# Perceiver layer on one core: the last cross attention tile's transposed context loaded whole, half of the tile ahead of it, and loads reordered

## The chip, the cores and the metric

The kernel runs on one core of a Trainium2 chip. The metric is the device time of one execution in microseconds. Three timed runs of the kernel before took 1383.98, 1384.17 and 1385.71 us; the median is 1384.17 us. All names of lines (L1049 and so on) are lines of the kernel before.

## The reference, cut to what matters

The input x has 16 batches of 64 latents of width 1024, the context has 16 batches of 1601 rows of width 1024. All of it is float32.

```python
x = x + xattn(layernorm(x), ctx, ctx, conv_w, conv_b, gamma, beta)
#   energy = einsum('bcn,bmn->bcm', x1, ctx);  attn = softmax(energy)
#   attn  /= 1e-9 + attn.sum(over the 64 latents)
#   t      = x1 - (conv_w @ (attn @ ctx) + conv_b)
#   out    = x1 + relu(batch_norm(t over all batches and columns))
x = x + diff_attention(layernorm(x), Wq, Wk, Wv, Wo, lambdas, g)   # 64 positions, 8 heads
x = x + ternary_ffn(layernorm(x), W1, b1, W2, b2)                 # weights made ternary, output to 4 bits
```

The context enters twice. The energies contract over its 1024 columns, so they need it transposed, with the columns on the partitions. The weighted sum contracts over its 1601 rows, so it needs it as it lies in memory.

## The kernel before, in words

**Tiles.** Two batches make one tile of 128 latents, so there are NT = 8 tiles, numbered 0 to 7. A context of 1601 rows is cut into 13 row blocks of 128 (the last one has 65). For each tile the natural context goes to `ctx_sb`, 1 MB for each row block (both batches), 13 MB in all, in eight groups `N_GROUPS`: blocks 8, 9, 10, 11, 12 alone, then 0 to 3 together (4 MB), 4 and 5, and 6 and 7 (2 MB each).

**Three sources of transposed context.** The first 1024 rows (blocks 0 to 7) are also held transposed in memory, written by the host, and come as eight "chunks" of 128 columns, 1 MB each, into a ring of six slots, `ctxT` (load_T, L408 to L413). Chunk c is used by `chunk_energies` (L949). The last 577 rows (blocks 8 to 12) aren't in memory in that form: TensorE transposes them out of `ctx_sb` (`pair_transposes`, L967), ScalarE copies batch 0 and VectorE batch 1 out of PSUM into `stg` (L699 and L1450), and `pair_energies` (L987) multiplies from there. Tiles 4 to 7 do it in ten "pairs": eight wide ones, each for 128 columns and the 512 rows of blocks 8 to 11 (8 transposes), and two for the 65 rows of block 12, "the tail" (8 small transposes each).

**A tile on TensorE**, in the order of the loop at L1072: the first four chunks of the next tile's energies, `weights_T` (L1017: 13 products that transpose the softmax weights and apply the convolution), `weigh_ctx` (L1035: the weighted sum over 13 row blocks, 104 instructions), chunks 4 to 6 of the next tile, its first wide pairs, chunk 7, then the other pairs, with `put_x1T` (the transposed latents of the tile after) among them. Softmax runs on VectorE and ScalarE while the next tile's first four chunks are computed. The last tile has no next one: there TensorE waits for the softmax.

**Order of the loads.** All of them but x_t and the stores are issued by SyncE, in the order written out at L420 to L470, and each is held until its place is free: `ctxT_used` counts chunks that TensorE has used, `pv_done` counts the groups of `weigh_ctx` that are done (eight for a tile). What is issued later lies behind what was issued before in the same queue. ScalarE issues x_t and stores each tile's result t (x1s) to memory (`n_dram`, L693).

**After the cross attention.** SyncE loads the seven stored tiles back at once (`tok`, 3.5 MB, L463, held until all chunks are used and the seventh store has landed), the input x in two halves (`xo`, 2 MB each, L467, after the first of tile 7's eight groups) and Wv (`wv_sb`, 4 MB, L469, after the fifth). After the last group come the weight scans (`w_scan`, four buffers of 0.5 MB, L473). When tile 7's sum is done, VectorE ends the batch norm's statistics, ScalarE applies scale, shift and relu to `tok` tile by tile (L721, L730), VectorE adds it to x and normalises (`norm2`), TensorE transposes the result (L1099), ScalarE copies that to `x2T` (L741), and the value product L1108 runs over eight tiles. In ScalarE's order the relu of tile t + 2 stands ahead of the copies of tile t (L732 to L746). Between its norms VectorE reduces the weight scans (L1504), then prepares the head loop.

## Time and profile before

| what | value |
|---|---|
| median of three runs | 1384.17 us |
| the profiled execution, its own time | 1385.26 us |
| its span, first to last instruction | 1383.5 us |
| mean granted TensorE clock | 0.989 |
| TensorE busy | 1335.8 us (97%) |
| VectorE busy | 879.6 us (64%) |
| ScalarE busy | 495.2 us (36%) |
| queue q1 (SyncE's loads), share of 16 DMA engines | 68.3% |
| read from memory | 308.40 MB |

The page cuts the span into 40 slices of 34.6 us. TensorE shows 9 tenths or more in nearly all of them. The DMA engines show 9 tenths in the first thirteen slices, at some 420 GB/s, and less from there on: these thirteen slices are the cross attention. A granted clock of 1.00 is 2.4 GHz, one of 0.50 is 1.2 GHz. The profiled execution's time is 1.8 us longer than its span and 1.1 us longer than the median.

### The profile page before, as it was taken

Reading aid. Unit: us, or ns where it says so; the run is one execution under the profiler, and the core shown is the slowest. Engines: PE = TensorE matmul, PEld = TensorE weight load, DVE = VectorE, ACT = ScalarE, POOL = GpSimd, SP = SyncE. Lnnn points to the kernel's source line nnn. Section 1 sums busy time; section 2 is a strip of 40 time slices with the busy share of each in tenths; the row PEclk is TensorE's granted clock in tenths of the full one; section 3 lists DMA queues with packets and bytes.
Section 4 is the critical chain, followed back from the end, with each engine's and each line's share of the span. In section 5 each row is a group of like instructions: output and inputs, shape, how many; then the busy total and the mean of one; then the engine's idle time right before and its main releaser. Section 6 shows DMA issues by size and latency. Waiting matters only on the chain.

```text
span 1383.5 us, 17858 instructions
## 1 busy us (share of the span) xinstructions
PE 1335.8 (97%) x6850; PEld 649.8 (47%) x6850; DVE 879.6 (64%) x1509; ACT 495.2 (36%) x766; POOL 2.4 (0%) x10
## 2 busy tenths in 40 slices
PE   6999999999999879999999999999999999999994
PEld 4564646445454434444545455444444444444442
DVE  3242423314242288788889897665999997776974
ACT  1121302113021122116777775112545455544432
POOL 0000000000000000000000000000000000000000
PEclk9999999999999989999999999999999999999998
DMA  9999999999999677846565569341487776222254
GB/s 383 419 421 420 421 422 420 422 421 421 422 391 399 241 291 257 318 149 169 154 175 154 159 188 306 142 167 37 162 268 243 231 266 203 77 77 76 77 179 153
DMA packets 141044, 356.25 MB, mean 258 GB/s; under 512 B 63008, under 2 KB 89760, under 8 KB 115360
## 3 DMA queue, kind: packets, MB, share of 16 engines
q1 hardware_dynamic: 137792, 343.56, 68.3%
q10 hardware_dynamic: 3168, 11.54, 2.1%
q8 instruction: 56, 0.92, 0.3%
q14 instruction: 28, 0.23, 0.0%
HBM read 308.40 MB, written 46.66 MB: 257 GB/s over the span
## 4 chain that ended last, share of the span: by engine, by line
PE 61%; issue 16%; DVE 11%; ACT 6%; DMA 5%; DVEq 0%; POOLq 0%; POOL 0%
PE ps L1049 13%; PE ps L1310 9%; PE ps L1221 8%; PE ps L963 7%; PE ps L1270 6%; PE ps L1108 5%; PE ps L1001 4%; PE ps L980 2%; PE ps L983 2%; DMA ctxT<-in_ctxT 2%; DVE t_ring L1623 2%; PE ps L1031 2%; ACT w_buf L755 2%; ACT w_buf L753 1%; DMA w_scan<-in_w2t 1%
## 5 line engine op out<-in xcount | busy, mean ns | idle before, releaser
L1359 PE MATMUL ps<-t_half,hl 128*128 128x512 f16 x896 | 193.5, 379 | 0.0
L1049 PE MATMUL ps<-ctx_sb,attnT 128*64 128x512 f32 (+1 forms) x832 | 180.3, 593 | 0.0
L699 ACT ACTIVATE stg<-ps 128x512 f32<-128x512 f32 (+1 forms) x80 | 44.3, 554 | 342.4 <-PE ps L980 173.3
L1359 PEld LDWEIGHTS ps<-t_half,hl 128*128 128x128 f16 x896 | 87.5, 98 | 105.9
L963 PE MATMUL ps<-ctxT,x1T 128*64 128x512 f32 x512 | 115.4, 596 | 1.0 <-DMA ctxT<-in_ctxT 1.0
L873 ACT ACTIVATE hl<-hb,al 128x512 f16<-128x512 f32 x112 | 79.2, 720 | 97.5 <-PE ps L1359 83.8
L1108 PE MATMUL ps<-wv_sb,x2T 128*128 128x512 f32 x256 | 113.4, 602 | 0.0
L1049 PEld LDWEIGHTS ps<-ctx_sb,attnT 128*64 128x64 f32 (+1 forms) x832 | 59.0, 137 | 115.3 <-issue 107.9
L1849 DVE SCALAR_TENSOR_TENSOR hl<-hb,al,hl 128x512 f16<-128x512 f32 x112 | 81.9, 749 | 48.7 <-ACT hl L873 48.5
L1221 PE MATMUL ps<-wo_sb,oT 128*128 128x512 f32 x256 | 111.6, 593 | 0.3 <-ACT oT L779 0.3
L1450 DVE COPY stg<-ps 128x512 f32<-128x512 f32 (+1 forms) x80 | 50.9, 639 | 80.7 <-PE ps L983 42.0
L1425 DVE SCALAR_TENSOR_TENSOR x1s<-ps,sw,x1s 128x512 f32<-128x512 f32 x16 | 12.0, 751 | 138.3 <-PE ps L1049 138.3
L1154 PE MATMUL ps<-xs,tw 128*128 128x512 f32 x192 | 85.0, 593 | 0.0
L1504 DVE TENSOR_REDUCE wmx<-w_scan 128x1 f32<-128x1024 f32 x64 | 75.1, 1213 | 13.8 <-DMA w_scan<-in_w2t 7.6
L1108 PEld LDWEIGHTS ps<-wv_sb,x2T 128*128 128x128 f32 x256 | 48.9, 194 | 58.9 <-issue 58.9
L1221 PEld LDWEIGHTS ps<-wo_sb,oT 128*128 128x128 f32 x256 | 48.0, 190 | 57.5 <-issue 56.8
L1001 PE MATMUL ps<-stg,x1T 128*64 128x128 f32 (+2 forms) x896 | 71.5, 308 | 0.0
L963 PEld LDWEIGHTS ps<-ctxT,x1T 128*64 128x64 f32 x512 | 37.9, 137 | 63.9 <-issue 60.1
L1154 PEld LDWEIGHTS ps<-xs,tw 128*128 128x128 f32 x192 | 35.5, 190 | 43.0 <-issue 39.4
L1001 PEld LDWEIGHTS ps<-stg,x1T 128*64 128x64 f32 x896 | 43.7, 137 | 15.9 <-issue 11.6
L753 ACT ACTIVATE w_buf<-w_buf 128x1024 f32<-128x1024 f32 x32 | 33.8, 1055 | 33.6 <-DVE t_ring L1623 33.6
L1270 PE MATMUL ps<-x3l,pieces 128*128 128x512 f16 x192 | 45.4, 379 | 0.0
(217 smaller groups left out, 1822.7 us busy)
## 6 DMA issues: line engine op xcount, KB each, us to landing
ctxT<-in_ctxT SPq DMA_DIRECT2D x64, 1024.0 KB, 22.5
ctx_sb<-in_ctx SPq DMA_DIRECT2D x40, 1024.0 KB, 17.7
ctx_sb<-in_ctx SPq DMA_DIRECT2D x8, 4096.0 KB, 27.6
ctx_sb<-in_ctx SPq DMA_DIRECT2D x16, 2048.0 KB, 31.5
w_scan<-in_w1t SPq DMA_DIRECT2D x32, 512.0 KB, 6.0
w_buf<-in_w1t SPq DMA_DIRECT2D x32, 512.0 KB, 4.1
w_scan<-in_w2t SPq DMA_DIRECT2D x32, 512.0 KB, 5.3
w_buf<-in_w2t SPq DMA_DIRECT2D x32, 512.0 KB, 4.7
```

The costliest lines, as they stand in the source:

```text
L873: A(hl[:, r % RING, 0, :], hs(LEFT[m], k), ACT.Copy, scale=al[:, 3:4]).then_inc(hi_ready, 1)
L963: ins = mm(bank(ea + g, m1 - m0)[C * b:C * b + C, :], x1T[:, q % 2, c, C * b:C * b + C], ctxT[:, k % SLOTS, b, m0:m1], start=(c == 0), sto ...
L1001: ins = mm(out[C * b:C * b + C, :], x1T[:, p % 2, c, C * b:C * b + C], stg[:, e % 4, b, i * w:i * w + w], start=(c == 0), stop=(c == NC - 1))
L1049: ins = mm(bank(ea + hf)[C * b:C * b + C, :], attnT[0:w, slots[mt], C * b:C * b + C], ctx_sb[0:w, mt, b, hf * BANK:hf * BANK + BANK], star ...
L1108: ins = mm(bank(2 * (t % 2) + hf), x2T[:, c, t * P:t * P + P], wv_sb[:, c, hf * BANK:hf * BANK + BANK], start=(c == 0), stop=(c == NC - 1))
L1154: ins = mm(bank(b), right, left, start=(fresh and c == 0), stop=(c == 3), skip_group_check=not fresh)
L1221: ins = mm(bank(2 * (t % 2) + hf), oT[:, c, t * P:t * P + P], wo_sb[:, c, hf * BANK:hf * BANK + BANK], start=(c == 0), stop=(c == H - 1))
L1270: ins = mm(bank(b), left[c // 4][:, c % 4 * P:c % 4 * P + P], part[:, c, j * BANK:j * BANK + BANK], start=(c == 0 and n == 0), stop=(c == ...
L1310: ins = mm(bank(b), left[:, c * P:c * P + P], x3_factor(m, n)[:, c, :], start=(fresh and c == 0 and n == 0), stop=(c == 3 and n == 1), ski ...
L1359: ins = mm(bank(b), hl[:, r % RING, n, s * P:s * P + P], t_half[:, r % BRING, :], start=(fresh and k == 0 and n == 0), stop=(k == HK - 1 a ...
L1504: V.tensor_reduce(wmx[:, n // WT, n % WT:n % WT + 1], buf[:, n % 4, :], AX.X, ALU.max, apply_absolute_value=True).then_inc(scanned, 1)
L1849: V.scalar_tensor_tensor(hl[:, r % RING, 1, :], left(r // HK, r % HK), al[:, 3:4], hl[:, r % RING, 0, :], ALU.mult, ALU.subtract).then_inc ...
```

## The change

`LOADED = (0, 0, 0, 0, 0, 0, 4, 8)` says how many of the eight wide column groups of a tile come from memory in transposed form. The host writes two more arrays: `ctxW`, rows 1024 to 1535 of each tile transposed, in four pieces of 1 MB that hold two column groups each, and `ctxE`, the 65 tail rows of tile 7 transposed, in two pieces of 0.25 MB whose contiguous runs are 520 bytes long.

- Tile 6 loads column groups 0 to 3 as two more uses of the ring and transposes groups 4 to 7 and the tail as before: six pairs in place of ten.
- Tile 7 transposes nothing. Groups 0 to 3 are two more uses of the ring, groups 4 to 7 go to `stg` ("apart"), the tail to two new buffers where x_t and the idle half of x1T lie. These loads wait until tile 6's energies are done.
- On TensorE chunk 7 of both tiles follows chunk 6 directly. The products with the loaded columns are new functions and are as many as before.
- In tile 6 ScalarE computes the square root for tile 7's norm after pair 0 in place of pair 2, and VectorE makes x1 of tile 7 after pair 1 in place of pair 5.
- SyncE: during tile 5's weighted sum the first four chunks of tile 7 are issued ahead of tile 6's groups 5 to 7, in one row. Tile 7's natural context is issued in the order 5, 7, 0, 1, 2, 6, 3, 4, the first of them after the sixth group of tile 6's sum.
- The reload of the seven tiles is split: tiles 0 and 1 where it was, tiles 2 to 6 behind Wv. The second half of x goes behind these. ScalarE waits for both parts of `tok` ahead of the relu of tile 2.

```diff
+LOADED = (0,) * (NT - 2) + (4, NC)
+def slots_of_tile(p):
+    ring = [(p, "chunk", c) for c in range(NC)] + [(p, "wide", i) for i in range(min(LOADED[p] // 2, 2))]
+    return ring if p < NT - 1 else ring + [(p, "apart", i) for i in range(2)]
...
+        tails = [sb("tail0", [P, NC // 2, 2, TAIL], 168 * KB), sb("tail1", [P, NC // 2, 2, TAIL], 180 * KB)]
...
+            def load_apart():
+                sp.wait_ge(e_done, first_pair(NT - 1))
+                for i in range(2):
+                    sp.dma_start(slot((NT - 1, "apart", i)), ctxW_in[NT - 1, 2 + i]).then_inc(apart_got, 16)
+                for i in range(2):
+                    sp.dma_start(tails[i][:, :, :, :], ctxE_in[i]).then_inc(apart_got, 16)
...
                     load_T(p + 1, range(7, NC))
+                    load_T(p + 1, range(min(LOADED[p + 1] // 2, 2)), "wide")
+                    if p + 1 == NT - 1:
+                        load_apart()
+                        next_N((5, 7, 0, 1, 2, 6, 3, 4))
+                        break
                     next_N(range(0, 5))
...
-                    load_T(p + 2, range(0, 4 if p < 2 else 2))
+                    load_T(p + 2, range(0, 4 if p < 2 or LOADED[p + 1] else 2))
                 next_N(range(5, 6))
-                if p >= 2 and p + 2 < NT:
+                if p >= 2 and p + 2 < NT and not LOADED[p + 1]:
                     load_T(p + 2, range(2, 4))
...
-            sp.wait_ge(ctxT_used, NC * NT)
+            sp.wait_ge(ctxT_used, len(USES))
             sp.wait_ge(n_stored, 16 * (NT - 1))
-            sp.dma_start(tok[:, 0:NT - 1, :], n_dram[0:NT - 1].rearrange("t p n -> p t n")).then_inc(n_in, 16)
+            load_tok(0, 2)
             sp.wait_ge(pv_done, G * NT - 7)
-            for i in range(2):
-                h4 = slice(4 * i, 4 * i + 4)
-                sp.dma_start(xo[:, h4, :], x_v[h4].rearrange("t p n -> p t n")).then_inc(s_in[i], 16)
+            load_xo(0)
             sp.wait_ge(pv_done, G * NT - 3)
             sp.dma_start(wv_sb[:, :, :], wv.rearrange("(c p) n -> p c n", p=P)).then_inc(wv_in, 16)
+            load_tok(2, NT - 1)
+            load_xo(1)
...
-                    if e == 2 and p + 1 < NT:
+                    if e == (2 if not LOADED[p] else 0) and p + 1 < NT:
                         sqrt(p + 2, slice(0, 1))
...
                 A(rs[:, 1, 0:1], rs[:, 0, 0:1], ACT.Sqrt).then_inc(root_ready, 1)
+                if t == 0:
+                    act.wait_ge(n_in, 32)
                 if t + 2 < NT:
                     relu(t + 2)
...
+            def loaded_energies(p):
+                wides = [u for u in slots_of_tile(p) if u[1] != "chunk"]
+                for j, use in enumerate(wides):
+                    if use[1] == "apart":
+                        pe.wait_ge(apart_got, 64)
+                    else:
+                        k = RING_NO[use]
+                        pe.wait_ge(ctxT_got[k % SLOTS], 16 * (k // SLOTS) + 16)
+                    for i in range(2):
+                        c = 2 * j + i
+                        for b in range(2):
+                            ins = mm(bank(2)[C * b:C * b + C, :], x1T[:, p % 2, c, C * b:C * b + C], halves(use)[:, i, b, :],
+                                     start=(c == 0), stop=(c == NC - 1))
+                    ins.then_inc(ctxT_used, 1)
...
-                if p + 1 < NT:
+                if p + 1 < NT and LOADED[p + 1]:
+                    chunk_energies(p + 1, range(4, NC))
+                    if p == 5:
+                        loaded_energies(6)
+                        two(pair_transposes, 6, 0)
+                        two(pair_transposes, 6, 2)
+                        two(pair_energies, 6, 0)
+                        later_pairs(6)
+                    else:
+                        loaded_energies(7)
+                        tail_energies(7)
...
-                    if e == 5 and p + 1 < NT:
+                    if e == len(pairs(p)) - 5 and p + 1 < NT:
                         make_x1(p + 1)
-                V.wait_ge(e_done, E * p + E - 2)
+                if p < NT - 1:
+                    V.wait_ge(e_done, first_pair(p + 1) - 2)
+                else:
+                    V.wait_ge(ctxT_used, used_by(p))
+                    own.done(V.tensor_reduce(mx4[:, 0:1], ps[:, ea * BANK:(ea + 2) * BANK], AX.X, ALU.max))
+                    V.wait_ge(ctxT_used, len(USES))
```

## Rows read from the trace of the kernel before

**Rows 1.** Windows view: PE, PEld, DVE, ACT, POOL busy us, granted clock, DMA share, GB/s

```profile
320.00:370.00 50.00, 50.00 (x305) 23.49 (x305) 15.29 (x40) 10.11 (x17) 0.00 (x0) 1.00 1.01 421
```

**Rows 2.** Waits of TensorE, first 480 us: who, for whom, total, times, longest

```profile
PE ps L1031 <- DVE conv_s L1481: 3.4, 1, 3.4
PE ps L963 <- DMA ctxT<-in_ctxT: 1.0, 2, 0.6
```

**Rows 3.** Chain of waits, context tiles 6 and 7: start us, us, what

```profile
376.38 1.90 PE ps L980 x16
385.81 1.87 PE ps L1001 x8
396.56 7.06 PE ps L963 x32
406.72 22.47 PE ps L1049 x104
429.19 5.15 PE ps L963 x24
449.40 1.15 PE ps L983 x16
450.55 2.82 PE ps L1001 x40
461.27 22.50 PE ps L1049 x104
```

**Rows 4.** Timeline of ScalarE, then VectorE, in tile 6's pairs

```profile
381.45 1.28 ACT L676 ACT_TABLE_LOAD   x1
...
387.49 0.82 DVE L1412 TENSOR_SCALAR x1s<-x_t,mv,rr 128x1024 f32<-128x1024 f32 x1
```

**Rows 5.** Issues of ctxT and their landing, from 340.5 and 380.2 us

```profile
L413 SPq DMA_DIRECT2D ctxT<-in_ctxT x2: 328/328/328, 340.5 to 342.3; - x2
DMA to landing us min/median/max: 15.2/15.6/16.0
...
L413 SPq DMA_DIRECT2D ctxT<-in_ctxT x1: 2348/2348/2348, 380.2 to 380.2; - x1
DMA to landing us min/median/max: 26.6/26.6/26.6
```

**Rows 6.** Windows of 5 us, columns as in rows 1

```profile
405.00:410.00 5.00, 5.00 (x32) 2.73 (x32) 3.48 (x13) 0.00 (x0) 0.00 (x0) 1.00 0.78 305
455.00:460.00 5.00, 3.30 (x17) 3.33 (x18) 1.82 (x8) 2.12 (x5) 0.00 (x0) 0.66 0.17 66
480.00:485.00 5.00, 3.74 (x18) 1.00 (x14) 2.62 (x4) 0.00 (x0) 0.00 (x0) 1.00 1.02 410
```

**Rows 7.** DMA view, 625.4 to 629.8 us; GB/s in 40 slices of 0.11 us

```profile
GB/s 0 0 0 0 0 0 0 147 251 226 214 214 219 216 212 216 207 193 61 7 149 0 0 0 0 0 0 0 0 0 0 74 0 0 0 0 0 0 0 149
DMA packets 1046, 0.30 MB, mean 69 GB/s; under 512 B 1040, under 2 KB 1040, under 8 KB 1044
```

**Rows 8.** Timeline of ScalarE, then TensorE, at the start of the value product

```profile
492.76 1.23 ACT L721 ACTIVATE tok<-tok,bnm 128x1024 f32<-128x1024 f32 x1
495.61 0.60 ACT L741 ACTIVATE x2T<-ps 128x512 f32<-128x512 f32 x1 [1.62 <-PE ps L1099]
...
496.35 9.22 PE L1108 MATMUL ps<-wv_sb,x2T 128*128 128x512 f32 x16
```

**Rows 9.** Issue of wv_sb and its landing

```profile
L469 SPq DMA_DIRECT2D wv_sb<-in_wv x1: 368/368/368, 476.9 to 476.9; - x1
DMA to landing us min/median/max: 15.5/15.5/15.5
```

**Rows 10.** Windows view, one stretch of the value product, columns as in rows 1

```profile
498.00:500.00 2.00, 2.00 (x4) 0.78 (x3) 1.49 (x9) 1.34 (x2) 0.00 (x0) 0.50 0.28 115
```

**Rows 11.** Timeline of VectorE: first scans, and a wait in the sixth value tile

```profile
500.66 4.59 DVE L1504 TENSOR_REDUCE wmx<-w_scan 128x1 f32<-128x1024 f32 x4
...
572.51 0.16 DVE L1389 RECIPROCAL rs<-rs 128x1 f32<-128x1 f32 x1 [1.07 <-ACT rs L734]
```

More of the change, by code:

```diff
@@ L58, with pairs, first_pair @@
 SINGLES = [(mt, half) for mt in range(TM, MT) for half in range(2)]
-PAIRS = [("wide", c) for c in range(NC)] + SINGLES[-2:]
-E = len(PAIRS)
-assert len(SINGLES) == E
+LOADED = (0,) * (NT - 2) + (4, NC)
+def pairs(p):
+    if p < BY_ROW:
+        return SINGLES
+    return [("wide", c) for c in range(LOADED[p], NC)] + (SINGLES[-2:] if p < NT - 1 else [])
+def first_pair(p):
+    return sum(len(pairs(q)) for q in range(p))
+def slots_of_tile(p):
+    ring = [(p, "chunk", c) for c in range(NC)] + [(p, "wide", i) for i in range(min(LOADED[p] // 2, 2))]
+    return ring if p < NT - 1 else ring + [(p, "apart", i) for i in range(2)]
+USES = [use for p in range(NT) for use in slots_of_tile(p)]
+USE_NO = {use: n for n, use in enumerate(USES)}
+RING_NO = {use: n for n, use in enumerate([use for use in USES if use[1] != "apart"])}
+RING_USES = list(RING_NO)
 H = 8
@@ L128, in constants, with build @@
     return c
-def build(nc, x, ctx, ctxT_in, small_w, wqk, wv, wo, lambdas, w1t, w2t, b2, consts, out):
+def build(nc, x, ctx, ctxT_in, ctxW_in, ctxE_in, small_w, wqk, wv, wo, lambdas, w1t, w2t, b2, consts, out):
     with ExitStack() as stack:
@@ L369, in done, with x1T_no @@
                 self.eng.wait_ge(self.s, self.start + self.n)
-        def pairs(p):
-            return SINGLES if p < BY_ROW else PAIRS
         def pair_no(p, e):
-            return 1 + (E + 1) * p + e
+            return 1 + p + first_pair(p) + e
+        def x1T_no(q):
+            return pair_no(q, 0) - 1
         def pair_bank(p, e, b):
@@ L384, in width, with slot, halves, used_by @@
             return P if mt < MT - 1 else TAIL
+        def slot(use):
+            return ctxT[:, RING_NO[use] % SLOTS, :, :] if use[1] != "apart" else stg[:, 2 * use[2]:2 * use[2] + 2, :, :]
+        def halves(use):
+            return slot(use) if use[1] == "apart" else slot(use).rearrange("p c (b m) -> p c b m", b=2)
+        def used_by(p):
+            return USE_NO[p, "chunk", NC - 1] + 1
         def unit_slots(units):
@@ L963, in chunk_energies @@
                             ins = mm(bank(ea + g, m1 - m0)[C * b:C * b + C, :], x1T[:, q % 2, c, C * b:C * b + C],
-                                     ctxT[:, k % SLOTS, b, m0:m1], start=(c == 0), stop=(c == NC - 1))
+                                     slot((q, "chunk", c))[:, b, m0:m1], start=(c == 0), stop=(c == NC - 1))
                     ins.then_inc(ctxT_used, 1)
@@ L969, in pair_transposes @@
                 n = pair_no(p, e)
-                for g in [e // 2] if e % 2 == 0 and (p < BY_ROW or e == 8) else range(4) if e == 0 else []:
+                for g in [e // 2] if e % 2 == 0 and p < BY_ROW else range(4) if e == 0 else [4] if e == len(pairs(p)) - 2 else []:
                     pe.wait_ge(ctx_in[g], 16 * p + 16)
@@ L1003, in pair_energies, with tail_energies @@
                 ins.then_inc(e_done, 1)
+            def loaded_energies(p):
[4 more added lines that the diff above has]
+                    else:
+                        k = RING_NO[use]
+                        pe.wait_ge(ctxT_got[k % SLOTS], 16 * (k // SLOTS) + 16)
[5 more added lines that the diff above has]
+                    ins.then_inc(ctxT_used, 1)
+            def tail_energies(p):
+                for c in range(NC):
+                    for b in range(2):
+                        ins = mm(bank(3, TAIL)[C * b:C * b + C, :], x1T[:, p % 2, c, C * b:C * b + C],
+                                 tails[c // 4][:, c % 4, b, :], start=(c == 0), stop=(c == NC - 1))
+                ins.then_inc(e_done, 1)
             def two(what, p, e):
@@ L1009, in later_pairs @@
             def later_pairs(p):
-                for e in range(4, E, 2):
+                n = len(pairs(p))
+                for e in range(4, n, 2):
                     two(pair_transposes, p, e)
@@ L1014, in later_pairs @@
                     put_x1T(p + 1)
-                two(pair_energies, p, E - 2)
+                two(pair_energies, p, n - 2)
             def weights_T(p):
@@ L1942, in _ @@
                         .then_inc(q_ready, 1)
-_INS = ("x", "ctx", "ctxT", "small", "wqk", "wv", "wo", "lambdas", "w1t", "w2t", "b2",
+_INS = ("x", "ctx", "ctxT", "ctxW", "ctxE", "small", "wqk", "wv", "wo", "lambdas", "w1t", "w2t", "b2",
         "consts")
```

47 lines of the change are left out of this document (27 added, 20 removed).

## The prediction

> **What bounds the kernel now.** I read the windows first, then TensorE's waits, the chain, the issues and landings of the loads, and the timelines around the start of the value product. Two resources are full. In a stretch of 50 us TensorE is busy for all 50.00 us at the full clock, and the DMA engines are at 1.01 of their capacity with 421 GB/s [rows 1]. So one must ask which of them makes the other wait. TensorE's waits answer it: over the first 480 us it waited 1.0 us for ctxT, and 3.4 us once for the softmax of tile 7 [rows 2]. The loads are just in time and TensorE's order of work sets the time. One full tile of TensorE is 57.96 us (from its chunks at 338.61 to those at 396.56 [rows 3]; the first is the same row one tile earlier). One tile of loads is 13 + 8 MB with x_t and the store of 0.5 MB each, 22 MB, and 1 MB (1024 KB) at 421 GB/s is 2.49 us: 54.8 us. The loads have 3 us to spare for each tile, and they are held back only by free places. At the end they have more: 305 GB/s at 405 to 410 us, and 66 GB/s at 455 to 460 us, when all context has landed [rows 6].
>
> Behind the cross attention the chain goes through the batch norm into the value product, which TensorE paces: in its sixth tile VectorE waits for a square root that stands on ScalarE behind the copy of a product [rows 11]. What arrives earlier at the value product therefore ends the kernel earlier by as much, unless scans or loads lag.
>
> **Part 1, the transposes that go.** Two wide pairs are 16 instructions in 1.90 us, the two tail pairs 1.15 us [rows 3]. None of it is hidden, since TensorE has no gap around them. Tile 6 loses four wide pairs, 2 x 1.90 = 3.8 us. Tile 7 loses eight and the tail, 4 x 1.90 + 1.15 = 8.75 us. The products remain: two wide column groups take 1.87 us from `stg` [rows 3], and from the ring at the same shape I take the same. The copies of ScalarE and VectorE that go with the pairs lie beside TensorE and are worth nothing.
>
> **Part 2, fewer pairs to hide behind.** Tile 6 keeps four wide pairs and transposes them back to back, with no chunk between. ScalarE copies pair 0, then loads the table of the square root (1.28 us [rows 4]), takes the root (one column, as the 0.16 us of [rows 11]) and only then copies pair 1. Pair 3 transposes into the bank of pair 1. From the start S of pair 0: transposed by S + 1.9 are pairs 0 and 1, ScalarE's copy of pair 0 ends near S + 1.4, table and root at S + 2.9, copy of pair 1 at S + 3.5. Pair 3 would start at S + 2.85 and starts near S + 3.6: 0.75 us lost. VectorE makes x1 (five short operations and 0.82 us [rows 4]) before its copy of pair 2, but TensorE has 1.87 us of products to do meanwhile. Bounds: 0 (the copies keep up) and 3.8 us (the gain of tile 6 gone); I take 0.75, the sum of the rows. Before, the same root stood after pair 2, where a product followed and hid it.
>
> TensorE's new times, before any wait for loads: tile 6's weighted sum ends 3.05 us earlier, at 429.19 - 3.05 = 426.1; tile 7's energies end at 453.37 - 11.8 = 441.6 (453.37 is the end of the last row of energies, 11.8 = 3.05 + 8.75); softmax wait and weights as before (453.37 to 461.27, 7.9 us [rows 3]); the last sum runs from 449.5 to 472.0.
>
> **Part 3, the added loads.** Tile 6 adds 2 MB, tile 7 4 MB and 0.5 MB of tail: 6.5 MB, 16 us of a full queue. I follow the queue from a landing of before: the ctxT load issued at 342.3 took 16.0 us and landed at 358.3 [rows 5]. Everything until then is unchanged. With the queue never empty, the landings follow by bytes:
> - to 375.7: 2 MB for tile 6's columns and its groups 0 to 4 (7 MB x 2.49 = 17.4). TensorE wants them at 378 and later.
> - Tile 7's first four chunks are held until tile 6's chunks 4 to 7 are used, so the first is issued at 373.0 (the sum before ends at 429.19 - 57.96 = 371.2, a chunk is 7.06 / 4 = 1.77 us); it lands near 379.5, the store of 0.5 MB filling the gap. Chunks 0 to 3 are there at 387, wanted at 393.5. Behind them in SyncE's order stand tile 6's groups 5 to 7 (8 MB, to 407); the first is wanted at 412, the last at 422.6.
> - tile 7's chunks 4 to 7 to 417 (wanted at 426), its four pieces of wide columns to 427 (wanted at 433 and 437).
> - the tail, 1024 runs of 520 bytes. The nearest row is a store of as many 256-byte runs: thirteen slices of 0.11 us near 214 GB/s, some 1.4 us [rows 7]. Bounds 1.3 us (bytes at the full rate) and 2.5 us (0.53 MB at 214 GB/s). I take 2.0.
> - tile 7's natural context, 13 MB and a store of 0.5 MB, to 462.4. The groups of the last sum want the first at 449.5 (it lands at 440) and the last at 468.5. Every context load has 5 us or more in hand. The counted sum is 358.3 + 41 MB x 2.49 + 2.0 = 462.4.
>
> SyncE can't issue without limit: with the last load 26.6 us from landing an issue itself took 2.35 us [rows 5]. That holds SyncE, not the queue.
>
> **Part 4, the reordered reload.** Now the queue is still full when the reload comes, where before it had run dry by 460 us. At 410 GB/s [rows 6] 1 MB takes 2.56 us. `tok` 0 and 1 (1 MB) land at 465.0, the first half of x (2 MB, issued after the first group of the last sum, 456.4) at 470.1, Wv (4 MB) at 480.3 against 476.9 + 15.5 = 492.4 before [rows 9], `tok` 2 to 6 (2.5 MB) at 486.7, the second half of x at 491.8. VectorE's first step on x (0.8 us behind 470.1) may hold the batch norm's statistics by under 1 us, which the wait below covers. Else the batch norm's chain moves with the last sum by 11.8 us. ScalarE would begin the relu of tile 2 at 492.76 - 11.8 = 481.0 [rows 8], but now waits until 486.7. Behind the relu on ScalarE stand both copies of x2T of tile 0, and TensorE's value product waits for the first of them; the root of tile 1 and VectorE's second norm stand behind them too. The product: 486.7 + 1.23 (relu) + 0.74 (start of the copy at 495.61 to the product at 496.35 [rows 8]) = 488.7. Before it was 496.35: 7.7 us earlier. So 4.1 us of the 11.8 stay in this wait, and the 0.75 us of part 2 cost nothing here.
>
> The scans were ready at 500.66 [rows 11], and four buffers of 0.5 MB behind the second half of x land from 493 on. VectorE begins then, 7.6 us earlier than before, in step with the product.
>
> **The clock.** TensorE restarts 1.9 us ahead of the product at 496.35, with transposes, and at 498 to 500 us it still has 0.50, the lower level, 1.2 GHz [rows 10]; the first 16 instructions take 9.22 us [rows 8]. Now it stands still for about 4 us more between the transposes and the product. If the clock rises as long after the product's start as before, nothing is lost; if the 1.9 us of transposes count anew at half speed, 0.95 us. I take 0.5.
>
> **Sum.** 7.7 - 0.5 = 7.2 us. The profiled execution of before is 1385.26 us with a span of 1383.5; the same with the change would be 1378.1 and 1376.3. The median lies 1.1 us under the profiled execution: 1384.17 - 7.2 = 1377.0 us.
>
> **A rule against it.** The Trainium skill, "DMA: Bandwidth & Descriptors", section "Bandwidth", says that transfers from memory are bound by the memory side at about 358 GB/s for a core, while a single core alone was measured near 425. By the first figure, an estimate, the 53.5 million bytes that the queue moves from 358.3 us to the reload's second part would take 149 us in place of 128, and the kernel would end some 14 us later than before. The trace sides with the second figure: 421 GB/s held [rows 1]. I leave the first 0.01, within rival C.
>
> **Rivals.**
> A, the reload does not bind: the 11.8 us arrive whole, 1372.4 us. For it: the value product needs only Wv and tile 0, and Wv comes early. Against it: the wait for `tok` 2 to 6 stands on ScalarE ahead of the needed copies, and it would have to land 5.7 us sooner than the bytes allow.
> B, the queue is some 4 us later than I count (the tail's short runs, a gap near 379, reads at 410 GB/s already in the context): each us there is one us of time, since only the reload waits. 1381 to 1384 us.
> C, slower: the rate of the queue. Where it was shallow it moved 305 GB/s [rows 6]. From 358.3 to 486.7 it has 51 MB to move (53.5 million bytes), which I count at a mean of 417 GB/s. From 7.2 us more (394 GB/s) the kernel loses; at 385 GB/s the reload lands 10.5 us later and the kernel takes about 1387.5 us. Against it: a deep queue showed 421 GB/s, and the change makes it deeper.
> D, the change does not do what it says: in tile 6 the pairs wait so long that nothing is won there. The wait for `tok` then covers most of it: 11.8 - 3.05 = 8.75 is still over 7.2, and the time stays near 1377.
>
> **How the numbers follow.** The forecast with D has 0.66, A 0.10, B 0.16, C 0.08. A measurement of this kernel can tell 0.2% (2.8 us) from no change. The forecast and A are faster by more; B gives half to within and half to faster; C a quarter to within. Faster 0.84, within 0.10, slower 0.06. The range runs from 1372.5, by A, to 1381.5, into B; what is left out is the upper part of B and C.
>
> **What would show it.** Right: TensorE without transposes between the last two weighted sums, its last sum ending near 472; `tok` in two issues, the second landing near 487; ScalarE waiting there some 5.7 us for a DMA at L721; the value product starting near 489; DMA at 9 tenths without a break up to 490 us. Wrong: a wait of TensorE for ctxT or ctx_sb in tile 6 or 7 of over 2 us (B or C), or no wait of ScalarE for `tok` (A).

## The result and the profile after

The changed kernel takes 1382.23 us (median of 20 runs, 1377.73 to 1385.18), the kernel before 1385.14 us beside it (20 runs, 1383.64 to 1390.09). The ratio is 0.9977 with the interval 0.9969 to 0.9986: 2.9 us faster where 7.2 were forecast, and above the forecast range of 1372.5 to 1381.5 us. The forecast of 1377.0 was counted from the 1384.17 us of three runs; from the 1385.14 measured now it would be 1377.9. The profiled execution of after took 1381.44 us, 3.8 us less than that of before.

The page of after (busy us with shares and counts, tenths and GB/s in 40 slices of 34.5 us, bytes):

```profile
span 1379.6 us, 17569 instructions
PE 1324.2 (96%) x6738; PEld 638.8 (46%) x6738; DVE 870.8 (63%) x1495; ACT 487.4 (35%) x752; POOL 2.4 (0%) x10
...
DMA  9999999999999997836565668441587776222264
GB/s 379 419 420 420 420 422 419 422 421 421 391 420 420 413 350 266 289 139 176 160 172 151 166 180 298 148 168 45 165 268 236 235 264 203 76 77 76 76 177 156
...
HBM read 315.22 MB, written 46.66 MB: 262 GB/s over the span
```

TensorE does 11.6 us less work (1335.8 us before), and the kernel gets back a quarter (medians) to a third (profiles) of it. The DMA row keeps its 9 for fifteen slices, to 517 us, where it was thirteen, and 6.8 MB more come from memory.

The chain of waits of after, columns as in [rows 3]:

```profile
379.42 3.43 PE ps L1077 x16
...
394.27 7.05 PE ps L1023 x32
...
433.76 6.87 PE ps L1077 x32
440.63 0.96 PE ps L1084 x32
...
465.74 22.34 DMA tok<-n_dram
...
489.25 0.58 ACT x2T L801
...
489.98 10.13 PE ps L1203 x16
```

Up to the value product this is what was forecast. Tile 7's chunks begin at 394.27 where it was 396.56 [rows 3]; tile 6's began 1.3 us later than before in this execution. Tile 6's stretch is 394.27 - 339.92 = 54.35 us (tile 6's chunks started at 339.92), 3.6 us less than 57.96. Tile 7's energies run without a transpose (14.7 us from 426.9 to 441.6). The reload's second part lands at 465.74 + 22.34 = 488.1, ScalarE's copy follows, and the product starts at 489.98 where it was 496.35 [rows 8]: 6.4 us are still there.

TensorE's waits from 20 to 640 us (who, for whom, total, times, longest), to be read beside [rows 2]:

```profile
PE ps L1203 <- ACT x2T L801: 3.4, 1, 3.4
PE ps L1023 <- DMA ctxT<-in_ctxT: 2.7, 4, 1.4
...
PE ps L1194 <- DVE x2s L1632: 1.2, 1, 1.2
PE ps L1040 <- ACT stg L757: 0.6, 1, 0.6
```

The waits for ctxT are 2.7 us, all four before 230 us in this execution and so ahead of everything that the change moves; in tiles 6 and 7 TensorE waits for no load. The third row is new: in the midst of the value product TensorE waits for VectorE's normalised tokens. Before it did so only for the first tile, 8.1 us, and that wait is the same after. The last is the stall of tile 6's pairs, 0.6 us.

Windows of 5 us of after, columns as in [rows 1], beside [rows 6]:

```profile
370.00:375.00 5.00, 5.00 (x26) 1.62 (x24) 3.81 (x6) 0.00 (x0) 0.00 (x0) 1.00 0.70 287
375.00:380.00 5.00, 5.00 (x26) 1.68 (x24) 0.63 (x3) 0.00 (x0) 0.00 (x0) 1.00 0.95 342
405.00:410.00 5.00, 5.00 (x28) 1.59 (x24) 1.38 (x4) 0.00 (x0) 0.00 (x0) 1.00 1.01 423
455.00:460.00 5.00, 5.00 (x26) 1.61 (x24) 0.00 (x0) 0.00 (x0) 0.00 (x0) 1.00 1.01 421
485.00:490.00 5.00, 1.63 (x9) 1.26 (x7) 3.64 (x7) 1.89 (x3) 0.00 (x0) 0.50 1.03 411
```

The queue has a gap at 370 to 380 us: the share is 0.70 and then 0.95 in two windows, 1.75 us of an empty queue, since tile 7's first chunks wait for their places. From 380 us on it is full to the end of the reload. TensorE's clock is at the lower level (0.50) just before the product.

VectorE's timeline of after, two rows, with the wait of the first in brackets, and below them the second in the kernel before:

```profile
495.69 4.99 DVE L1604 TENSOR_REDUCE wmx<-w_scan 128x1 f32<-128x1024 f32 x4 [3.37 <-DMA w_scan<-in_w1t]
...
620.21 0.75 DVE L1722 TENSOR_SCALAR t_ring<-w_buf,thr 128x1024 f16<-128x1024 f32 x1
```

```profile
623.17 0.75 DVE L1622 TENSOR_SCALAR t_ring<-w_buf,thr 128x1024 f16<-128x1024 f32 x1
```

The first scan starts 4.97 us earlier than at 500.66 [rows 11]. The first piece of the ternary weights, which follows when VectorE is through with its scans, starts only 2.96 us earlier. From there to the end of the span both kernels take the same (1379.6 - 620.21 = 759.4 us; before 1383.5 - 623.17 = 760.3 us). So the missing time is between the start of the value product and the end of VectorE's scans. VectorE's waits for the weight scans from 485 to 625 us say what it did there (who, for whom, total, times, longest), before:

```profile
DVE wmx L1504 <- DMA w_scan<-in_w2t: 7.6, 6, 2.8
DVE rs L1389 <- ACT rs L734: 6.2, 8, 1.5
DVE wmx L1504 <- DMA w_scan<-in_w1t: 5.9, 10, 1.1
```

after:

```profile
DVE wmx L1604 <- DMA w_scan<-in_w1t: 14.1, 11, 3.5
DVE wmx L1604 <- DMA w_scan<-in_w2t: 7.8, 6, 4.4
DVE rs L1484 <- ACT rs L792: 3.9, 7, 1.7
```

13.5 us for the scans before, 21.9 us after. The waits for ScalarE's root fell from 6.2 to 3.9 us.

The chain of waits tells which engine sets the time in this stage. Its last row on TensorE and its first load of a scan, before:

```profile
564.88 6.88 PE ps L1108 x16
...
576.57 6.83 DMA w_scan<-in_w2t
```

after:

```profile
544.81 6.88 PE ps L1203 x16
...
556.50 7.68 DMA w_scan<-in_w1t
```

Before, the chain stays on TensorE for 75.4 us from the start of the product (496.35 to 571.8) and then goes through VectorE, its scans and their loads to the first ternary piece, 51.4 us. After, it is on TensorE for 61.7 us (489.98 to 551.7) and on VectorE's side for 68.5 us. So even in the kernel before TensorE did not pace this stage to its end, and after the change VectorE takes over 13.7 us sooner.

### The profile page after: what moved, and what is told of

It reads as the page before. It is cut to its first block, busy times and chain, and to the rows that moved or that the text cites. A ratio compares the mean times of both kernels' runs of the same rounds, so it can differ in the third digit from the quotient of the medians.

```text
span 1379.6 us, 17569 instructions
## 1 busy us (share of the span) xinstructions
PE 1324.2 (96%) x6738; PEld 638.8 (46%) x6738; DVE 870.8 (63%) x1495; ACT 487.4 (35%) x752; POOL 2.4 (0%) x10
## 4 chain that ended last, share of the span: by engine, by line
PE 58%; issue 16%; DVE 11%; DMA 8%; ACT 6%; DVEq 0%; POOLq 0%; POOL 0%; SPq 0%; ACTq 0%
PE ps L1133 13%; PE ps L1405 9%; PE ps L1316 8%; PE ps L1023 7%; PE ps L1365 6%; PE ps L1203 4%; DMA ctxT<-in_ctxT 3%; PE ps L1061 3%; DVE t_ring L1723 2%; PE ps L1115 2%; ACT w_buf L815 2%; PE ps L1043 2%; DMA tok<-n_dram 2%; ACT w_buf L813 1%; DMA w_scan<-in_w2t 1%
## 5 line engine op out<-in xcount | busy, mean ns | idle before, releaser
L757 ACT ACTIVATE stg<-ps 128x512 f32<-128x512 f32 (+1 forms) x66 | 36.3, 552 | 298.3 <-PE ps L1043 168.9
L1545 DVE COPY stg<-ps 128x512 f32<-128x512 f32 (+1 forms) x66 | 41.7, 635 | 67.0 <-PE ps L1043 40.4
L1061 PE MATMUL ps<-stg,x1T 128*64 128x128 f32 (+2 forms) x816 | 58.9, 294 | 0.0
L1365 PE MATMUL ps<-x3h,pieces 128*128 128x512 f16 x192 | 45.4, 379 | 0.0
```

Source lines behind the costliest of these rows:

```text
L1061: ins = mm(out[C * b:C * b + C, :], x1T[:, p % 2, c, C * b:C * b + C], stg[:, e % 4, b, i * w:i * w + w], start=(c == 0), stop=(c == NC - 1))
L1365: ins = mm(bank(b), left[c // 4][:, c % 4 * P:c % 4 * P + P], part[:, c, j * BANK:j * BANK + BANK], start=(c == 0 and n == 0), stop=(c == ...
```

## The experiments

One number sums up the place of the loss: the stretch from the start of the value product to the first ternary piece. The first four columns of numbers are from one profiled execution of each kernel, the last two from the timed runs; the ratio is to runs of the kernel before that were made beside them (their medians are 1384.6 to 1385.4 us). The rest of the kernel, from the first ternary piece to the end, took 759.4 to 761.5 us in all of them. Two cautions. Kernels that are the same up to the product start it at moments up to 2.9 us apart (before, c1 and d2: 494.7 to 497.6; changed, a1, b4 and d1: 488.6 to 490.7). And where the profiled execution lies far from the median (b1 by 6.9 us, b2 by 3.8, c1 by 3.0), its row shows an unusual execution.

| kernel | product starts | stretch | waits for scans | profiled execution, us | median, us | ratio to before |
|---|---|---|---|---|---|---|
| before | 496.35 | 126.8 | 13.5 | 1385.3 | 1385.1 | |
| changed | 489.98 | 130.2 | 21.9 | 1381.4 | 1382.2 | 0.9977 |
| a1, the same again | 489.28 | 133.6 | 25.8 | 1384.2 | 1384.3 | 0.9987 |
| a2, tile 7 only | 490.35 | 131.3 | 23.2 | 1382.9 | 1383.1 | 0.9978 |
| a3, relu moved | 486.68 | 132.7 | 22.4 | 1380.7 | 1381.8 | 0.9972 |
| a4, x behind scans | 491.12 | 125.9 | 17.0 | 1378.3 | 1379.0 | 0.9955 |
| b2, old reload | 492.91 | 129.4 | 19.1 | 1385.6 | 1381.8 | 0.9982 |
| b3, a3 and a4 | 486.29 | 134.6 | 24.9 | 1382.3 | 1382.2 | 0.9977 |
| b4, store late | 488.62 | 126.9 | 18.3 | 1376.9 | 1376.9 | 0.9941 |
| d1, small store early | 490.72 | 127.5 | 18.6 | 1379.5 | 1378.7 | 0.9945 |
| c3, a3, a4 and b4 | 486.95 | 128.1 | 18.4 | 1378.1 | 1376.5 | 0.9940 |
| c4, a2 and b4 | 487.46 | 126.5 | 17.9 | 1375.5 | 1375.9 | 0.9943 |
| d3, c4 and a4 | 489.93 | 126.8 | 18.8 | 1378.4 | 1377.8 | 0.9941 |
| b1, before with the new reload | 496.76 | 126.7 | 16.9 | 1385.7 | 1392.6 | 1.0048 |
| c1, before, store late | 494.72 | 124.4 | 11.3 | 1381.9 | 1384.9 | 0.9996 |
| c2, b1, store late | 499.28 | 127.0 | 17.0 | 1388.5 | 1388.1 | 1.0022 |
| d2, before, store twice | 497.61 | 126.0 | 14.7 | 1385.9 | 1387.2 | 1.0009 |

**a1, the changed kernel once more.**

> The changed kernel once more, unchanged. Its 20 times lay between 1377.7 and 1385.2 us, those of the kernel before mostly between 1383.6 and 1386.7. Theory 1 (the reload ends the wait): what varies from run to run is the landing of tok 2 to 6, so in a profile with another total time the value product starts at another moment than 489.98 us, and the rest follows by the same amount. Theory 2 (VectorE's scans): the product starts within 1 us of 489.98 in any profile, and the difference arises between there and the first ternary piece (620.21 us), in VectorE's waits for w_scan. Theory 3 (clock): it arises in the first 16 instructions of the value product, 10.13 us here.

1384.27 us (11 runs, 1378.58 to 1386.99), ratio 0.9987 [0.9977, 0.9997]. The profiled execution took 1384.24 us, 2.8 us more than the first one, with the product even 0.7 us earlier; its stretch is 3.4 us longer and the waits for scans are 3.9 us more. That is Theory 2. TensorE's waits in its value product:

```profile
PE ps L1194 <- DVE x2s L1632: 5.3, 5, 2.2
```

and VectorE's waits for the scans:

```profile
DVE wmx L1604 <- DMA w_scan<-in_w1t: 19.0, 11, 4.9
DVE wmx L1604 <- DMA w_scan<-in_w2t: 6.8, 5, 2.8
```

One of them can be followed through three engines, in the timeline of all of them:

```profile
520.72 1.22 DVE L1604 TENSOR_REDUCE wmx<-w_scan 128x1 f32<-128x1024 f32 x1 [4.86 <-DMA w_scan<-in_w1t]
...
525.70 0.20 ACT L792 ACTIVATE rs<-rs 128x1 f32<-128x1 f32 x1 [4.72 <-DVE rs L1617]
...
527.78 1.09 PE L1194 MATMUL ps<-cst,x2s 128*128 128x128 f32 x8 [0.56 <-DVE x2s L1632]
```

VectorE's scan waits 4.86 us for its weights. Behind the scan on VectorE stands the variance of the next tile, so ScalarE's root waits 4.72 us, VectorE normalises late, and TensorE, which has used up its lead by then, waits for x2s. So a late scan becomes time of the kernel. In this execution the chain of waits goes through the scans and their loads in every tile of the product. How late they are changes from run to run: the kernel's runs lie 8 us apart.

**a2, tile 6 as before, tile 7 loaded.**

```diff
-LOADED = (0,) * (NT - 2) + (4, NC)
+LOADED = (0,) * (NT - 2) + (0, NC)
```

> Only tile 7 takes its columns from memory, tile 6 transposes all of them as in the kernel before. TensorE saves 9.5 us in place of 11.8, the queue has 2 MB less to move (5.0 us). Theory 1: the last sum ends near 474.3, tok 2 to 6 land near 483.1, ScalarE's wait for them is under 1 us in place of 5.07, the value product starts near 487.3, 2.7 us earlier than with both tiles; the time is some 1379 us or less. Theory 2: the scans land 5 us earlier too (first one near 490.7 in place of 495.7), so VectorE no longer lags behind TensorE, and the time falls by 3 to 5 us, to 1377 to 1379. Rival, that only the number of transposes counts: 1384.5 us, 2.3 us slower than with both tiles.

1383.05 us (12 runs), 0.9978 [0.9966, 0.9991]: the half of tile 6 is worth nothing that can be measured (the interval is 1.7 us to either side). Both theories had expected 1377 to 1379 us and missed. The reload landed at 488, not at 483; the windows of this kernel show why (columns as in [rows 1]):

```profile
420.00:425.00 5.00, 5.00 (x26) 1.62 (x24) 0.00 (x0) 0.00 (x0) 0.00 (x0) 1.00 0.19 76
425.00:430.00 5.00, 5.00 (x26) 1.72 (x24) 0.84 (x2) 0.00 (x0) 0.00 (x0) 1.00 0.99 369
```

With 2 MB less to load the queue runs dry at 420 us, since tile 7's natural context is held until the sixth group of tile 6's sum; the 2 MB are not saved, only waited out.

**a3, the relu of tile 2 behind the first copies, and a4, the second half of x behind the first scans.** The first takes the wait for the reload out of the way of the product, the second gives the scans their place in the queue.

```diff
@@ a3, ScalarE, t == 0
-                    act.wait_ge(n_in, 32)
-                if t + 2 < NT:
+                if 0 < t and t + 2 < NT:
                     relu(t + 2)
... (both copies of x2T)
+                if t == 0:
+                    act.wait_ge(n_in, 32)
+                    relu(2)
@@ a4, SyncE
-            load_xo(1)
             sp.wait_ge(pv_done, G * NT)
...
                 scan_load(n, w_scan)
+            load_xo(1)
```

> ScalarE's wait for tok 2 to 6 and the relu of tile 2 stand behind the two copies of x2T of tile 0, so TensorE's value product does not wait for the reload. Theory 1: the product starts near 486.6 in place of 489.98 and the kernel is 3 us faster than the changed one, near 1379. Theory 2: VectorE's first scan still begins near 495.7, since its data lands then; TensorE gains 3.4 us of lead over VectorE and gives it back by the head loop, time unchanged within 1 us, near 1382.

> The second half of x is loaded behind the first four weight scans in place of ahead of them. Theory 1: the value product starts unchanged near 490 and the time stays near 1382. Theory 2: the first scans land 5 us earlier, VectorE starts them at 492.3 (when its norm is done) in place of 495.7, and the kernel gains 2 to 3.4 us, 1379 to 1380.

a3: 1381.82 us (7 runs), 0.9972 [0.9959, 0.9984]. The product starts 3.3 us earlier and the kernel is no faster than the changed one; the stretch is 2.5 us longer, which is within what the changed kernel itself showed (130.2 and 133.6). a4: 1379.04 us (10 runs), 0.9955 [0.9940, 0.9971]. The product starts 1.1 us later and the kernel is 3 us faster than the changed one (its interval just touches that of the first measurement and is clear of a1's): the first scan starts at 493.4, and the stretch is the shortest but one. In these two the end follows VectorE's scans, not the product, as each Theory 2 expected.

**b3, both together.**

> The changed kernel with both edits: the relu of tile 2 behind the copies of x2T of tile 0, and the second half of x behind the first four scans. The product starts near 486.7 and VectorE's scans near 492. Theory 1: the start of the product counts, 3.4 us are gained on the variant with the second edit alone (1379.0): near 1376. Theory 2: with the product that early VectorE is the bound of the value stage, TensorE waits for x2s in several tiles, and the time is within 1 us of the variant with the second edit alone, 1378 to 1379.

1382.23 us (11 runs), 0.9977 [0.9965, 0.9988]. Both expected times were missed. The scans began at 491.0, the product at 486.3, and nothing came of it, not even what a4 had gained. What Theory 2 said of the engines is there, though: TensorE's waits for VectorE in the value product, and the chain's first load of a scan:

```profile
PE ps L1195 <- DVE x2s L1633: 6.4, 5, 2.1
...
493.39 9.61 DMA w_scan<-in_w1t
```

From there to 589 us the chain of waits goes through VectorE, its scans and their loads (and ScalarE's short roots), with TensorE in none of it: VectorE paces the product up to its last tile and a half.

The start of the scans isn't the whole of it either: 24.9 us of waits for them came later. Something slows their loads in the middle of the stage.

**b4, the store of x behind the copies of the product.** In this stage ScalarE stores each tile of x (0.5 MB) through its own queue. In b4 it does so after `put_v(t - 1, 1)` in place of before it.

```diff
-                act.wait_ge(xs_ready, t + 1)
-                act.dma_start(x_dram[:, t, :], xo[:, t, :]).then_inc(x2_put, 16)
                 if t >= 1:
                     put_v(t - 1, 1)
+                act.wait_ge(xs_ready, t + 1)
+                act.dma_start(x_dram[:, t, :], xo[:, t, :]).then_inc(x2_put, 16)
```

> The changed kernel, but ScalarE issues the store of the new x (x_dram, 0.5 MB per tile) behind the second copy of the values, some 7 us later in each tile, when VectorE is at its norms and not at its scans. The product starts near 490 and the first scan near 495.7 as in the changed kernel. Theory 2 in its full form (the scan loads are slow because the store shares the DMA engines with them): VectorE's waits for w_scan fall from some 22 us in all to 15 or less, and the time to 1379 to 1380. Theory 1: no effect, 1382 to 1384.

1376.91 us (5 runs, 1376.72 to 1378.06), 0.9941 [0.9924, 0.9958]: 5 us less than the changed kernel, more than either theory had expected, though the waits for scans fell less (to 18.3 us, not to 15). That this is also the 1377.0 of the prediction is a coincidence. The five runs lie 1.3 us apart, where twenty of the changed kernel lay 7.5 apart. Of the 4.5 us between the two profiled executions 3.4 are in the stretch and 1.4 in an earlier product, which the edit cannot have caused (it stands behind it). The issues and landings of scans and store in the changed kernel (issue duration, times of the first and last issue, us to landing):

```profile
L531 SPq DMA_DIRECT2D w_scan<-in_w1t x25: 327/328/825, 500.7 to 558.8; - x25
DMA to landing us min/median/max: 3.7/6.7/10.7
...
L804 ACTq DMA_DIRECT2D x_dram<-xo x7: 326/326/337, 501.0 to 590.1; - x7
DMA to landing us min/median/max: 5.1/8.1/9.4
```

and in b4:

```profile
L531 SPq DMA_DIRECT2D w_scan<-in_w1t x24: 327/328/954, 500.6 to 556.2; - x24
L531 SPq DMA_DIRECT2D w_scan<-in_w2t x1: 328/328/328, 558.0 to 558.0; - x1
DMA to landing us min/median/max: 3.5/5.4/9.4
...
L806 ACTq DMA_DIRECT2D x_dram<-xo x7: 326/327/356, 505.4 to 593.0; - x7
DMA to landing us min/median/max: 2.6/3.2/6.9
```

The store takes 3.2 us where it took 8.1, and the scans 5.4 where they took 6.7. VectorE has four buffers and asks for a scan only when one is free, so a slower landing can go directly into its waits, which are now:

```profile
DVE wmx L1604 <- DMA w_scan<-in_w1t: 10.3, 8, 3.4
DVE wmx L1604 <- DMA w_scan<-in_w2t: 8.0, 7, 2.6
```

**b1 and b2, the reload alone.** b1 is the kernel before with the new order of the reload and ScalarE's wait, b2 the changed kernel with the old order and without the wait.

```diff
@@ b2
-            load_tok(0, 2)
+            load_tok(0, NT - 1)
             sp.wait_ge(pv_done, G * NT - 7)
             load_xo(0)
+            load_xo(1)
             sp.wait_ge(pv_done, G * NT - 3)
             sp.dma_start(wv_sb[:, :, :], wv.rearrange("(c p) n -> p c n", p=P)).then_inc(wv_in, 16)
-            load_tok(2, NT - 1)
-            load_xo(1)
...
-                if t == 0:
-                    act.wait_ge(n_in, 32)
```

> The kernel before with the reordered reload alone (tok 0 and 1, first half of x, Wv, tok 2 to 6, second half of x, and ScalarE's wait), nothing loaded in place of transposed. The last sum ends at 483.8 as before. By bytes Wv lands near 489.7, tok 2 to 6 near 496, the second half of x near 501, the scans from 502.5. Theory 1 (the reload alone): the value product starts near 498, 1.8 us later than before, time near 1387. Theory 2 (VectorE's scans): on top of it the first scan begins near 502.5 in place of 500.7 and VectorE loses its lead over TensorE, time 1387 to 1389.

> The changed kernel with the reload of the kernel before: tok 0 to 6 in one load, both halves of x, then Wv, and no second wait on ScalarE. The last sum ends near 472. By bytes Wv lands near 492, so the value product starts near 492.5, 2.5 us later than in the changed kernel, but the scans land right behind it, from 493.5, and VectorE starts them near 493.6 in place of 495.7. Theory 1 (the start of the product sets the time): 2 us slower than the changed kernel, 1384 to 1386. Theory 2 (VectorE's lead counts): the scans are no longer late beside the product, no lag arises, 1380 to 1382, not slower than the changed kernel.

b1: 1392.59 us (12 runs, 1385.70 to 1397.88), 1.0048 [1.0031, 1.0064], worse than the 1387 to 1389 expected. The profiled execution was its fastest and so doesn't show the loss. b2: 1381.79 us (12 runs), 0.9982 [0.9969, 0.9996], the same as with the new order and as Theory 2 expected, though its product starts 3 us later (in an execution that took 3.8 us more than the median). The reordering, which was to bring the product earlier, brings nothing at the end while the store stands at its old place.

**c1 and c2, the late store in the kernel before and in b1.** Same edit as b4.

> The kernel before with one edit, the store of x_dram behind the second copy of the values. With the same edit the changed kernel went from 1382.2 to 1384.3 us (two measurements) to 1376.9. Theory 2 (the store hurts only where VectorE has no lead left): in the kernel before VectorE waits in each value tile for ScalarE's root, so shorter waits for w_scan buy little there, 1383.5 to 1385. Theory 4 (the later store is worth the same to any version): 1379 to 1380.

> The kernel before with the reordered reload alone (measured 1392.6 us, 8 us slower than before, though its value product started only 0.4 us later in the profile) and with the store late. Theory 2: those 8 us are the collision of the late scans with the store, and they go: 1385 to 1386.5. Theory 4: 1392.6 less the 5 to 7 us that the edit is worth anywhere, but nothing special, and c1 shows the same gain; if c1 shows none, more than 1390 here would leave the loss to the reordered reload itself.

c1: 1384.90 us (11 runs), 0.9996 [0.9986, 1.0007]: no change, as Theory 2 expected. The place of the store costs the kernel before nothing, the changed one 5 us. It is not that the store meets no scans in the kernel before. There it lands as late as in the changed kernel, and the edit helps its landing as much. Before, then c1:

```profile
L744 ACTq DMA_DIRECT2D x_dram<-xo x8: 326/326/327, 496.5 to 594.1; - x8
DMA to landing us min/median/max: 2.6/7.4/8.2
...
L746 ACTq DMA_DIRECT2D x_dram<-xo x8: 326/326/327, 494.8 to 599.5; - x8
DMA to landing us min/median/max: 2.6/2.8/5.9
```

The scans land in 5.9 us before and in 5.2 in c1, where the changed kernel and b4 had 6.7 and 5.4. So the two streams meet in both kernels, and in one of them it costs nothing at the end.

c2: 1388.14 us (9 runs), 1.0022 [1.0012, 1.0032], above the 1385 to 1386.5 expected: by the medians 4.5 of b1's 8 us are the store, by the ratios 3.6 of 6.6; b1 and c2 were not timed side by side. The rest stays. The profiles show 1.9 us of it: from the start of the last weighted sum to that of the product it takes 37.0 us in b1 and c2 (459.7 to 496.76, 462.3 to 499.28) and 35.15 in the kernel before, c1 and d2.

**c3 and c4, what is the best of it.** c3 is a3, a4 and b4 in one, c4 is b4 without tile 6's half (a2's edit).

> The changed kernel with the relu of tile 2 behind the copies, the second half of x behind the first scans, and the store late. The value product starts near 486.5 and the scans near 491. Theory 1 (with the collision gone the start of the product sets the time): 3.3 us less than the store alone, near 1373.6. Theory 2: VectorE's own work is nearly TensorE's (13.4 us and the scan waits against 14.6 us for a tile), so part of the 3.3 us is lost again: 1375 to 1376.

> Only tile 7 loaded, and the store late. Theory 1: the value product starts where the reload lets it, as in the profile with tile 7 only (490.35), since the queue ran empty for 4 us at 420 us and lands the reload as late as with both tiles: within 1 us of the changed kernel with the store late, 1376.9. Rival: the 3.8 us of tile 6's transposes arrive in the time: 1379.5 to 1380.5.

c3: 1376.54 us (5 runs), 0.9940 [0.9927, 0.9954]. c4: 1375.94 us (5 runs, 1375.48 to 1378.65), 0.9943 [0.9930, 0.9955]. Neither can be told from b4: c4 as its Theory 1 expected, c3 0.5 us above its Theory 2 and 2.9 above its Theory 1. c4 is the simplest of the kernels that beat both before and the changed one, with 2 MB less to load: tile 7, the reordered reload and the late store are enough. Whether the reload must be reordered for it isn't known, as no run has the late store with the old order of the changed kernel.

**d1, d2 and d3, the store's bytes or its place.** d1 stores columns 0 to 31 at the old place and the other 992 at the late one. d2 is the kernel before with a second store of the same bytes beside the first, to a scratch array. d3 is c4 with a4's edit.

```diff
@@ d1
-                act.dma_start(x_dram[:, t, :], xo[:, t, :]).then_inc(x2_put, 16)
+                act.dma_start(x_dram[:, t, 0:32], xo[:, t, 0:32]).then_inc(x2_put, 16)
                 if t >= 1:
                     put_v(t - 1, 1)
+                act.dma_start(x_dram[:, t, 32:N], xo[:, t, 32:N]).then_inc(x2_put, 16)
@@ d2
+                act.dma_start(x_dram2[:, t, :], xo[:, t, :]).then_inc(x2_put, 16)
```

> The changed kernel with the store split: 32 of the 1024 columns (16 KB) at the old place, the other 992 at the late place. ScalarE's order is the old one with one issue more. Theory A (the store's bytes share the DMA engines with the scan loads): as with the whole store late, 1376.5 to 1378. Theory B (the issue's place in ScalarE's order): as the changed kernel, 1382 to 1384.

> The kernel before with the store doubled at its old place, the second copy into a scratch tensor that nothing reads: 1 MB in place of 0.5 MB beside the scan loads of each tile, 1.25 us more of the queue. Theory A: VectorE's lead of some 1.1 us in each tile is used up and the loss passes on, 1388 to 1393, with a wide spread from run to run. Theory B: the issue costs 0.3 us on ScalarE and nothing follows, 1384.5 to 1386.

> Tile 7 only, the store late, and the second half of x behind the first four scans. If late scans still cost something with the store out of the way, 1 to 2 us less than without the last edit (1375.9): 1374 to 1375. If VectorE keeps up already, no change, 1375.5 to 1376.5.

d1: 1378.73 us (6 runs, 1376.00 to 1379.82), 0.9945 [0.9929, 0.9961]. With the wait and an issue at the old place but a thirtieth of the bytes, most of the gain is there: mainly it is the bytes at that moment, not ScalarE's standing in the wait. (It is 0.7 us above what Theory A expected, and its interval overlaps b4's.) d2: 1387.23 us (12 runs), 1.0009 [0.9998, 1.0020]: the median is 2.3 us up, below what Theory A expected and above Theory B, and the interval reaches no change, so it settles nothing. d3: 1377.82 us (6 runs), 0.9941 [0.9926, 0.9955]: with the store out of the way, the second half of x behind the scans adds nothing (both expected ranges lay lower, at 1374 to 1376.5).

## Why the prediction was wrong

- **Part 1 held.** Tile 6's stretch is 3.61 us shorter (3.05 forecast), tile 7's energies 9.49 us (8.75). The loaded products take 3.43 us for four column groups, 0.3 less than 2 x 1.87 from `stg`. a2 shows the worth of tile 6's share: none that can be measured, which rival D had said too, for another reason.
- **Part 2 was right.** ScalarE's copy holds TensorE 0.6 us where 0.75 were taken.
- **Part 3 was right but for the gap.** No context came late because of the added loads, and the queue is full to 490 us. The energies end at 441.59 (forecast 441.6), the last sum at 472.16 (472.0). That these agree to 0.2 us is luck: the two tiles saved 13.1 us (3.61 + 9.49) in place of 11.8, and this execution began tile 6 1.3 us later than the one before. Of the two figures of the Trainium skill, "DMA: Bandwidth & Descriptors", section "Bandwidth", the trace agrees with the one near 425 GB/s for a single core: 421 and 423 GB/s held.
- **Part 4 was right up to the product, a little late.** The reload landed at 488.1 (forecast 486.7), the product started at 489.98 (488.7). That is rival B with 1.3 us of its 4, and its named gap: 1.75 us of empty queue at 370 to 380 us. The median of 1382.23 us lies in rival B's range, 1381 to 1384, but by luck: the other 3 us were lost behind the start of the product, of which B says nothing.
- **The clock** took 0.9 us: the first 16 instructions needed 10.13 us for 9.22 [rows 8], the upper bound of 0.95. In a1, with nearly the same wait ahead of it (3.5 us for 3.4), they took 8.72, so it isn't a fixed price.
- **The step that failed** is that TensorE paces the value product, with the sentence drawn from it, "What arrives earlier at the value product therefore ends the kernel earlier by as much, unless scans or loads lag", with the one under part 4 that VectorE begins its scans "7.6 us earlier than before, in step with the product". The premise was read from one wait in the sixth tile [rows 11]. In the same trace the chain leaves TensorE right there, at 571.8 us, and goes through VectorE's scans for the last 51.4 us. The sum has no term for the scans' own loads. Their first start was 4.97 us earlier, not 7.6, with 3.37 us of waiting for a DMA, and the waits for scans are 8.4 us more in all, that one included (21.9 against 13.5). Not all of these reach the end: 2.3 us stand in place of waits for a root (3.9 us of them, 6.2 before). In the stretch 130.2 - 126.8 = 3.4 us were lost, 0.9 of them the clock. So 6.4 us at the product are 3.0 at the first ternary piece; the profiles say 3.9 at the end of the span, and the medians 2.9. The forecast had weighed the scans only as ready at 500.66 and had not asked how much of VectorE's time in the stage was waiting, though the trace of before had it.

**What is shown and what isn't.** Shown: the time is lost between the start of the product and the end of VectorE's scans (the stretch and the chain of waits, changed and a1); an earlier product doesn't help (a3, b3; b2's later one doesn't hurt); the bytes of ScalarE's store at its old place cost the changed kernel some 5 us (b4; 3.5 by d1, which leaves ScalarE's wait where it was) and the kernel before none (c1). Not shown: why the same store costs nothing before. It isn't that store and scans don't meet there, as the landings of before and c1 say. The reading that fits is how much VectorE has in hand. Before, the chain stays on TensorE for 75.4 us of the stage, and VectorE waits 6.2 us for a root that stands behind TensorE's product, so a later scan can be made up in these waits; in the profile of c1 the chain is on TensorE through the whole stage. After, these waits are 3.9 us, and the chain turns to VectorE after 61.7 us, in a1 from the first scan on. The reading has a gap: by the chain of before the last 51.4 us of the stage are VectorE's too, and yet the median gained nothing in c1. No run varied this by itself; d2, made to use up what VectorE has in hand in the kernel before, is inconclusive. Of the 3.3 us by which b1 with the late store (c2) is still slower than before, 1.9 are the later start of the product; the rest is open.

## What to carry to other kernels

An earlier start of a stage is worth its time only if every stream that feeds the stage comes earlier too: follow the chain of waits to the end of the stage, list for each engine in it how long it waits for its own loads, and take the least lead as the gain. A closed loop of small loads (a few buffers, the next asked for when one is free) feels the latency that a store in another queue adds once the engine behind it has nothing in hand: here moving that store by one step brought 5 us, where the change itself had brought 3, and in the kernel before it brought nothing. A wide spread of runs can be a sign of such a meeting, but not a sure one: the changed kernel's runs lay 7.5 us apart and b4's 1.3, but b3's, with the store at its old place, only 2.7.

## What the hardware showed unexpectedly

- A store of 0.5 MB from ScalarE's queue takes 8.1 us to land (median) when it is issued ahead of the product's copy, beside the scans, and 3.2 us behind it; the scans of 0.5 MB take 6.7 and 5.4 us. In the kernel before it is 7.4 and 2.8 us for the store, 5.9 and 5.2 for the scans. The mean rate of the stage is far below the 421 GB/s of a full queue (266 and 289 GB/s in the slices from 517 to 586 us), so the average rate didn't tell of this.
- In a3 the product starts 3.3 us earlier and the end doesn't move; a kernel whose TensorE is busy 96% of its time can in one stage be held by an engine that is busy 63% of the whole.
